# Experts after eight of sixteen counts, eleven expert weight buffers, and the third shared pair behind the experts

## What was changed

- Experts begin once eight counts are done; the other eight are made in the experts' first five steps (BESIDE).
- Of the shared part, pair 5 and downs 4 to 7 move behind the experts; the first downs move ahead of the ranks.
- Expert weights have eleven buffers. Six lie in the arena, where wq and wo were, and are loaded at the start; five are loaded ahead of the last store of rows. wq is loaded when expert 8 is done, wo when expert 10 is done, on the same SyncE queue, between pieces of w13 and w2.
- The experts' row transposes, middle transposes and downs have one PSUM bank each instead of two.
- VectorE splits six pieces between the experts, two before the first combine and two after it; GpSimd makes gathers 12 to 15 between scatters.

```diff
@@ -35,6 +35,8 @@
 TAIL = 12
 ZROW = E * CAP
 XB = (0, 1, 6, 7)
+GB, UB = (0, 1, 0, 0, 2, 6), (2, 3, 2, 1, 3, 7)
+NW, NL, GL = 11, 5, 12
 def mix_order():
...
@@ -62,15 +64,27 @@
 def shared_order():
-    steps = [("rank", 0), ("gate", 3), ("cum", 0), ("down", 0)]
-    rest = [("down", 1), ("down", 2), ("down", 3), ("up", 3), ("gate", 4), ("up", 4), ("gate", 5), ("up", 5)]
-    rest += [("down", t) for t in range(4, 8)]
-    for e, step in enumerate(rest):
-        steps += [("count", e), step]
-    return steps + [("count", e) for e in range(len(rest), E)]
+    steps = [("down", 0), ("down", 1), ("rank", 0), ("down", 2), ("cum", 0), ("down", 3)]
+    steps += [("count", e) for e in range(4)]
+    for e, step in enumerate([("gate", 3), ("up", 3), ("gate", 4), ("up", 4)]):
+        steps += [step, ("count", 4 + e)]
+    return steps
 SHARED = shared_order()
+BESIDE = {0: (8,), 1: (9, 10), 2: (11, 12), 3: (13, 14), 4: (15,)}
+
+
+def slot(e):
+
+    return e if e < NW else e - NW
+
+
+def later_bank(e):
+
+    return 4 if e % 2 == 1 and e < 8 else 7
+
+
 STEPS = B * AH // 2
...
@@ -201,25 +215,29 @@
         zeros = eoS[:, 0, :]
         upperf = eoS[:, 1, 0:P]
-        NW = 5
         place[0] = 6144
-        wgu = at([NW, KT, 2 * IE])
-        wd = at([NW, 2, D], IH)
+        EW = KT * 2 * IE + 2 * D
+        wgu, wd = [], []
+        for i in range(NL):
+            wgu.append(at([KT, 2 * IE]))
+            wd.append(at([2, D], IH))
+        for i in range(NW - NL):
+            x = arena[:, i * EW:(i + 1) * EW]
+            wgu.append(x[:, 0:KT * 2 * IE].rearrange("p (k n) -> p k n", k=KT))
+            wd.append(x[0:IH, KT * 2 * IE:EW].rearrange("p (j d) -> p j d", j=2))
         sw = sb("sw", [P, 2 * KT * IS + 3 * D])
         swg = sw[:, 0:KT * IS].rearrange("p (k n) -> p k n", k=KT)
         swu = sw[:, KT * IS:2 * KT * IS].rearrange("p (k n) -> p k n", k=KT)
         swd = sw[:, 2 * KT * IS:2 * KT * IS + 3 * D].rearrange("p (k n) -> p k n", k=3)
-        ysb = [xlnT[:, :, :].rearrange("p k t -> p (k t)").rearrange("p (t d) -> p t d", t=NT),
-               sw[:, 0:NT * D].rearrange("p (t d) -> p t d", t=NT)]
+        ysb = [work[:, i * NT * D:(i + 1) * NT * D].rearrange("p (t d) -> p t d", t=NT) for i in range(2)]
         AJ = AH // 2
-        early2 = work[:, 0:4096 + 4 * 512]
-        cT = early2[:, 0:AJ * AQ].rearrange("p (j q) -> p j q", j=AJ)
-        cQ = early2[0:96, AJ * AQ:AJ * AQ + 2 * AJ * P].rearrange("p (j t c) -> p j t c", j=AJ, t=2)
-        dT = early2[:, 3584:4608].rearrange("p (j k) -> p j k", j=AJ)
-        dK = early2[:, 4608:5632].rearrange("p (j c) -> p j c", j=AJ)
-        nT = early2[:, 0:AJ * D].rearrange("p (j d) -> p j d", j=AJ)
+        cT = work[:, 6144:6144 + AJ * AQ].rearrange("p (j q) -> p j q", j=AJ)
+        cQ = work[0:96, 7680:7680 + 2 * AJ * P].rearrange("p (j t c) -> p j t c", j=AJ, t=2)
+        dT = work[:, 6144:7168].rearrange("p (j k) -> p j k", j=AJ)
+        dK = work[:, 11264:12288].rearrange("p (j c) -> p j c", j=AJ)
+        nT = work[:, 6144:6144 + AJ * D].rearrange("p (j d) -> p j d", j=AJ)
         early = Pw[:, :, :].rearrange("p j d -> p (j d)")
         kv = early[:, 0:512].rearrange("p (t c) -> p t c", t=NT)
...
@@ -452,13 +473,23 @@
             sp.dma_start(swd[0:IS - 2 * P, 2, :], a["swd"][2 * P:IS, :]).then_inc(ld_ffn0, 16)
             sp.dma_start(swg[:, :, :], a["swg"].rearrange("(k p) n -> p k n", p=P)).then_inc(ld_sh, 16)
             sp.dma_start(swu[:, :, :], a["swu"].rearrange("(k p) n -> p k n", p=P)).then_inc(ld_sh, 16)
-            sp.dma_start(wq, a["wq"].rearrange("(h k) d -> k h d", k=P)).then_inc(ld_attn, 16)
-            sp.dma_start(wo, a["woT"].rearrange("(h k) d -> k h d", k=P)).then_inc(ld_attn, 16)
             sp.dma_start(kcqT, a["kcqT"].rearrange("(t q) n -> q t n", q=96)).then_inc(ld_attn, 16)
             sp.dma_start(qrT, a["qrT"].rearrange("r (h q) -> r h q", h=AH)).then_inc(ld_attn, 16)
             sp.dma_start(krT, a["krT"].rearrange("r (h c) -> r h c", h=AH)).then_inc(ld_attn, 16)
             sp.dma_start(kckv, a["kckv"].rearrange("k (h c) -> k h c", h=AH)).then_inc(ld_attn, 16)
+            def load_expert(e):
+                f = slot(e)
+                done = ld_we[f] if f < NL else ld_early
+                if e >= NW:
+                    sp.wait_ge(exd_mm, e - NW + 1)
+                gw, uw = (a[n][e, :, :].rearrange("(k p) n -> p k n", p=P) for n in ("wg", "wu"))
+                sp.dma_start(wgu[f][:, :, 0:IE], gw).then_inc(done, 16)
+                sp.dma_start(wgu[f][:, :, IE:2 * IE], uw).then_inc(done, 16)
+                sp.dma_start(wd[f], a["wd"][e, :, :].rearrange("(j p) n -> p j n", p=IH)).then_inc(done, 16)
+
+            for e in range(NL, NW):
+                load_expert(e)
             sp.wait_ge(zero_ready, 1)
             for y in ysum:
                 for t in range(NT + 1):
...
@@ -476,33 +507,29 @@
                     sp.wait_ge(wst_free, c - 1)
                 sp.dma_start(dst, src).then_inc(ld_w13[c % 2], 16)
-            def load_expert(e):
-                f = e % NW
-                if e >= NW:
-                    sp.wait_ge(exd_mm, e - NW + 1)
-                gw, uw = (a[n][e, :, :].rearrange("(k p) n -> p k n", p=P) for n in ("wg", "wu"))
-                sp.dma_start(wgu[:, f, :, 0:IE], gw).then_inc(ld_we[f], 16)
-                sp.dma_start(wgu[:, f, :, IE:2 * IE], uw).then_inc(ld_we[f], 16)
-                sp.dma_start(wd[:, f, :, :], a["wd"][e, :, :].rearrange("(j p) n -> p j n", p=IH)).then_inc(ld_we[f], 16)
-
             for g in range(B):
+                if g == B - 1:
+                    sp.wait_ge(mix_mm, MIX["back", 4 * B - 1])
+                    for e in range(NL):
+                        load_expert(e)
                 sp.wait_ge(xln_ready, 2 * g + 2)
                 sp.dma_start(xrows[g * S:(g + 1) * S, 0:D].rearrange("(t p) d -> p t d", p=P), xln[:, :, :],
                              ).then_inc(st_x, 16)
             sp.wait_ge(wgt_ready, 1)
             sp.dma_start(xrows[:, D:XW].rearrange("(t p) e -> p t e", p=P), wgt[:, :, :]).then_inc(st_x, 16)
-            sp.wait_ge(mix_mm, MIX["back", 4 * B - 1])
-            for e in range(NW):
-                load_expert(e)
             sp.wait_ge(kvr_ready, 1)
             load_split(0)
             load_split(1)
             for e in range(NW, E):
                 load_expert(e)
-                if e % 2 == 1:
-                    load_split((e - 1) // 2)
-            load_split(8)
-            load_split(9)
+            load_split(2)
+            sp.wait_ge(exd_mm, 9)
+            sp.dma_start(wq, a["wq"].rearrange("(h k) d -> k h d", k=P)).then_inc(ld_wq, 16)
+            load_split(3)
+            sp.wait_ge(exd_mm, NW)
+            sp.dma_start(wo, a["woT"].rearrange("(h k) d -> k h d", k=P)).then_inc(ld_wo, 16)
+            for c in range(4, 10):
+                load_split(c)
             for i in range(2):
                 sp.wait_ge(st_y[i], 16 * (E // 2))
...
@@ -743,24 +777,24 @@
                     pair_sums(u)
                 if u in AHEAD:
                     what, n = AHEAD[u]
-                    shared_in(n, *((swg, 0) if what == "gate" else (swu, 2)))
-
-
-            pe.wait_ge(mix_evac, len(MIX))
+                    shared_in(n, what)
+
             def shared_down(t):
                 pe.wait_ge(shm_ready, 3 * (t // 4) + 3)
-                pe.wait_ge(cumT_ready, 1)
-                if t >= 2:
+                if t >= 6:
                     pe.wait_ge(shd_add, t - 1)
+                elif t >= 4:
+                    pe.wait_ge(exo_ready, E)
                 for i in range(3):
                     m = min(P, IS - i * P)
-                    mm = pe.matmul(bank[4 + t % 2][:, 0:D], smid[0:m, i, t % 4 * P:(t % 4 + 1) * P], swd[0:m, i, :],
+                    mm = pe.matmul(bank[t if t < 4 else 4 + t % 2][:, 0:D], smid[0:m, i, t % 4 * P:(t % 4 + 1) * P], swd[0:m, i, :],
                                    start=i == 0, stop=i == 2)
                 mm.then_inc(shd_mm, 1)
             def rank_sums():
+                pe.wait_ge(mix_evac, len(MIX))
                 pe.wait_ge(sel_ready, B)
                 mm = pe.matmul(bank[4][:, 0:P], upper[:, :], selb[:, :, :].rearrange("p t e -> p (t e)"),
                                start=True, stop=True)
...
@@ -780,17 +814,17 @@
             def counts_spread(e):
                 pe.wait_ge(cumT_ready, 1)
-                for h, done in ((0, cnt_dve), (1, cnt_act)):
-                    if e > 0:
+                for h, done, bk in ((0, cnt_dve, 5 + e % 2), (1, cnt_act, later_bank(e))):
+                    if h == 1 and e > 8:
                         pe.wait_ge(done, e)
-                    pe.matmul(bank[6 + h][:, :], identf[0:E, e:e + 1].to_broadcast([E, P]), cumT[:, h * 512:(h + 1) * 512],
+                    elif e >= 2:
+                        pe.wait_ge(done, e - 1)
```

(164 more changed lines are left out.)

## The program it belongs to

```python
def _L0_ffn_ref(hidden_states, gate_w, w_gate, w_up, w_down, sw_gate, sw_up, sw_down):
    E, K, I = (16, 4, 176); IS = 352; CAP = 128
    scores = softmax(x @ gate_w.T)
    topk_w, topk_i = top_k(scores, K)
    ...
    slot = jnp.where(rank < CAP, rank, CAP)      # rank of a token among its expert's
    buf = jnp.full((E, CAP + 1), T).at[se, slot].set(tok)[:, :CAP]
    xg = xpad[buf]
    gact = silu(einsum('ech,ehi->eci', xg, w_gate))
    mid = gact * einsum('ech,ehi->eci', xg, w_up)
    eout = einsum('eci,eih->ech', mid, w_down) * wbuf[..., None]
    y = zeros((T + 1, h)).at[buf.reshape(-1)].add(eout.reshape(-1, h))[:T]
    shared = silu(x @ sw_gate) * (x @ sw_up) @ sw_down
    return y + shared
x = x + L0_xattn(ctx, layernorm(x))
x = x + L0_ffn(layernorm(x))
x = x + L1_xattn(layernorm(x), ctx)
x = x + L1_ffn(layernorm(x))
```

## The kernel as it stood

| | |
|---|---|
| median of 3 runs | 517.18 us (516.64 to 519.93) |
| the profiled execution | 516.9 us, span 515.1 us |
| TensorE busy | 453.8 us, 88% of the span |
| VectorE, ScalarE, GpSimd busy | 309.5, 268.8, 211.5 us |
| TensorE's share of the chain that ended last | 69% |
| DMA | 33.69 MB, mean 65 GB/s |

### Profiler output for the unedited kernel

One profiled execution on the slowest core, in us unless ns is written; L12 is line 12 of the kernel. 1 busy time (PEld: TensorE's weight loads), 2 busy tenths in 40 slices (PEclk: granted clock), 3 DMA queues, 4 the chain that ended last, 5 costly groups with the idle time before them and its releaser, 6 DMA issues.

```text
span 515.1 us, 9695 instructions
## 1 busy us (share of the span) xinstructions
PE 453.8 (88%) x3220; PEld 296.5 (58%) x3228; DVE 309.5 (60%) x954; ACT 268.8 (52%) x696; POOL 211.5 (41%) x369
## 2 busy tenths in 40 slices
PE   3898788897788798978899999999999999799995
PEld 2555455554544434555577666766776676466663
DVE  4887746557744556467462576466746738466563
ACT  1577667765633344323256666546626636425552
POOL 1685556655405034456440344333424414232331
PEclk9999999999989899789999999999999999999999
DMA  8998000000010562398945000000000000000000
GB/s 221 332 245 240 2 1 2 3 0 22 2 42 21 126 191 54 83 242 208 227 58 165 23 7 2 1 1 2 3 0 1 1 1 2 0 1 11 22 21 32
DMA packets 34577, 33.69 MB, mean 65 GB/s; under 512 B 5888, under 2 KB 32864, under 8 KB 34272
## 3 DMA queue, kind: packets, MB, share of 16 engines
q1 hardware_dynamic: 30224, 28.14, 19.3%
q0 software_dynamic: 3072, 4.33, 4.7%
q10 hardware_dynamic: 1232, 0.60, 0.5%
HBM read 26.44 MB, written 6.62 MB: 64 GB/s over the span
## 4 chain that ended last, share of the span: by engine, by line
PE 69%; DVE 13%; ACT 8%; issue 6%; POOL 2%; DMA 1%; ACTq 0%; DVEq 0%; POOLq 0%
PE bank L956 6%; PE bank L991 6%; PE bank L973 5%; PE bank L1006 5%; PE bank L820 5%; PE bank L1063 4%; PE bank L1019 4%; PE bank L634 4%; PE bank L710 3%; PE bank L595 3%; PE bank L844 2%; PE bank L1086 2%; DVE work L1519 2%; PE bank L654 2%; PE bank L758 2%
## 5 line engine op out<-in xcount | busy, mean ns | idle before, releaser
L1983 POOL TENSOR_SCALAR work<-work,R 128x256 f32<-128x256 f32 x128 | 59.0, 479 | 87.2 <-DVE R L1789 87.2
L1344 ACT ACTIVATE work<-bank,nmx 128x256 f32<-128x256 f32 x128 | 58.9, 472 | 46.8 <-DVE nmx L1778 46.7
L1921 POOL TENSOR_SCALAR work<-work,M 128x256 f32<-128x256 f32 x128 | 60.4, 487 | 38.8 <-DVE M L1519 38.6
L1519 DVE CUSTOM_DVE_ANT_0 work<-bank,Nw 128x256 f32<-128x256 f32 x128 | 46.5, 419 | 12.8 <-PE bank L602 12.4
L1778 DVE TENSOR_REDUCE nmx<-bank 128x2 f32<-128x512 f32 x64 | 41.1, 683 | 15.5 <-PE bank L991 15.5
L1153 ACT ACTIVATE bank<-bank 128x512 f32<-128x512 f32 x64 | 34.5, 584 | 23.1 <-PE bank L602 22.9
L634 PE MATMUL bank<-ident,work 128*128 128x128 f32 x256 | 36.8, 282 | 5.7 <-issue 5.4
L1160 ACT ACTIVATE work<-bank 128x512 f32<-128x512 f32 x64 | 35.5, 604 | 7.2 <-PE bank L634 7.2
L1783 DVE COPY arena<-bank 128x256 f32<-128x256 f32 x32 | 13.6, 424 | 42.0 <-PE bank L1006 42.0
L1972 POOL DMA_INDIRECT ysum<-eoS,idxs x16 | 28.0, 1750 | 26.1 <-ACT eoS L1266 20.6
L956 PE MATMUL bank<-arena,Nw 128*128 128x256 f32 x128 | 36.1, 405 | 1.5 <-ACT arena L1323 0.9
(11 more groups left out here) (215 smaller groups left out, 912.9 us busy)
## 6 DMA issues: line engine op xcount, KB each, us to landing
work<-in_wg SPq DMA_DIRECT2D x16, 176.0 KB
work<-in_wu SPq DMA_DIRECT2D x16, 176.0 KB
work<-in_wd SPq DMA_DIRECT2D x16, 176.0 KB
ysum<-eoS SPq DMA_DIRECT2D x18, 128.0 KB, 9.3
arena<-in_wq SPq DMA_DIRECT2D x1, 2048.0 KB, 11.0
arena<-in_woT SPq DMA_DIRECT2D x1, 2048.0 KB, 17.8
arena<-in_kcqT SPq DMA_DIRECT2D x1, 1536.0 KB, 20.3
Pw<-in_w13T SPq DMA_DIRECT2D x4, 352.0 KB, 5.7
```

Of the source, the lines that this page charges most:

```text
L1344: act.activation(E2[:, g % 2, t, h, :], bank[SB[(2 * g + h) % 3]][:, t * S:(t + 1) * S], ACT.Exp, bias=nmx[:, g % 2, t, h:h + 1], accum_ou ...
L1519: dve.tensor_tensor_reduce(L[:, i % 4, t, :], bank[XB[i % 4]][:, t * S:(t + 1) * S], maskN[:, g, t, :], 1.0, -3.4e38, ALU.add, ALU.max, M[ ...
L1921: pool.tensor_scalar(L[:, i % 4, t, :], L[:, i % 4, t, :], -1.0, M[:, i % 4, t:t + 1], ALU.mult, ALU.add).then_inc(d_ready, 1)
L1983: pool.tensor_scalar(E2[:, g % 2, t, h, :], E2[:, g % 2, t, h, :], R2[:, g % 2, t, h:h + 1], 1.0, ALU.mult, ALU.mult).then_inc(en2_ready, 1)
```

## Timing with the edit

Change in run time: +3.5%.

The changed kernel takes 536.0 us (median; 531.76 to 538.04) where the kernel before takes 517.11 us: a ratio of 1.0348, 95% interval 1.0295 to 1.0401. Compared once more, in a second set of runs, it is 1.0252 (1.0166 to 1.0338). Ratios leave disturbed runs out, so they can differ a little from the quotient of two medians. The profiled execution took 531.76 us, span 529.9 us, 14.8 us above the span of before.

A forecast was written before the change was run, and what follows sets the result against it. TensorE was taken to set the end where the change acts, between routing and attention. About 18 us won against 17 us lost gave about 1 us faster: 516 us, 8 times in 10 between 504 and 523.

The forecast's parts named there:

- gain of 18 us: Between routing and attention: idle time and slow clock won back on TensorE from selection, counts and expert weight waits, together about 18 us.
- loss of 17 us: At the experts: weight pieces queued behind wq and wo stall TensorE twice, each followed by a slow stretch, 17 us in all.
- that case near 501 us: SyncE queue: if pieces don't queue behind the big transfers, most of the 18 us stays, time near 501 us.
- two stalls of 6 to 7 us: TensorE among the experts, waiting for VectorE's pieces 3 and 4: 6 to 7 us each, plus about 2 us slow clock.
- the 9 to 11 of the forecast: SyncE queue: some 9 to 11 us until the piece behind wq or wo is there.
- 4 each time: Experts: TensorE can run about one and a half experts, 4 us, before needing VectorE's next product.
- The 8.0 us of waits for weights: Experts' first matmul: the five weight buffers cost 8.0 us of waits; with eleven, no expert should wait.
- slow matmuls: Experts' matmuls after a weight wait: four take 2.69 us instead of 1.19; three or four waits cost some 5 us more.
- the 3.0 us for the selection: TensorE's wait for the last selection: 3.0 us won, filled by shared downs.
- the 2.3 us in the counts: TensorE's idle time in the last counts: 2.3 us won.
- The case named for the slow side: Experts: both blocks last 11 us or more and scatters, sharing GpSimd with four late gathers, also hold experts: some 525 us.

## Looking back

### Why the prediction was wrong

The forecast was 516 us, 504 to 523, from a gain of 18 us and a loss of 17 us that nearly cancel. Measured were 536.0 us, 3.5% slower (2.5% in a second comparison).

**The main cause was in the forecast.** VectorE splits later weights, piece by piece, between the experts, and two of those pieces now stand behind the 2 MB transfers of wq and wo on the one SyncE queue. VectorE waits 10.25 and 10.68 us for them, and TensorE 9.8 and 7.1 us in turn. With pieces 3 to 5 issued ahead of the transfers, and nothing else changed, the ratio to the kernel before falls from 1.0348 (1.0252 in the second comparison) to 1.0009. With only the second transfer put behind its pieces it is 1.0084. With the transfers on ScalarE's queue, it is 1.0047. So the order on that queue accounts for most of what the change lost. Without it the change is still worth nothing, while the forecast put that case near 501 us: with the transfers on ScalarE's queue (521.07 us) the experts, with the work moved behind them added, end 6.2 us ahead of the kernel before in the profile, and 8.5 us are lost after them.

**The loss was mis-sized.** The forecast put two stalls of 6 to 7 us and 2 us of slow clock behind each: 17 us. TensorE waited 18.2 us in four waits. An early one of 1.1 us, for piece 2 behind the last expert weights, was not foreseen. The pieces behind wq and wo landed after 10.9 and 10.3 us, within the 9 to 11 of the forecast; it was the slack that it had wrong. TensorE ran on for 2.8 and 5.3 us after VectorE had stopped, not 4 each time, and once a piece was there, VectorE needed another 2.4 and 1.7 us until the tile that TensorE waited for was ready, which the forecast left out: 10.25 less 2.8 plus 2.4 makes the 9.8, and 10.68 less 5.3 plus 1.7 the 7.1. After the waits an expert's round ran at the lower of TensorE's two clock levels, 1.2 GHz (granted clock 0.50 from 238.5 to 243.4 us and 0.53 from 253.3 to 257.6), worth 2.6 and 2.0 us by the lines of the timeline. That is some 22.8 us instead of 17.

**The gain was about right at the experts' end.** The third shared pair (3.44 us) and four shared downs (5.40 us) were only moved behind the experts, so the 262.17 us at which the last expert ended compare with 264.18 as 271.0: 6.8 us lost. The chain that ended last of the changed kernel, then of the kernel before, where attention's first matmuls (L864) follow the experts directly:

```profile
262.17 3.44 PE bank L744 x8
...
268.36 5.40 PE bank L791 x24
```

```profile
264.18 2.75 PE bank L864 x32
```

With 22.8 us lost to the waits, some 16.0 us remain as won, against 18 forecast. The 8.0 us of waits for weights are gone, with slow matmuls worth some 4 us, not 5, because only two of the four waits were followed by any. Of the 3.0 us for the selection half came back as a wait of the shared downs for their own input, and the 2.3 us in the counts stayed. The rest of the remainder was not taken apart.

**The step that failed is that nothing behind the experts was put into the sum.** The forecast treated that work as moved, at no cost. But VectorE's splits of pieces 6 to 9 moved with it, onto the path: the loads of the scattered sums stand on the queue behind those of pieces 8 and 9, which wait until pieces 6 and 7 are split, and ScalarE does not write attention's weights before the tenth piece is split, because the kernel keeps both in the same tile. From the experts' end attention opens after 31.7 us, where before it was 19.2 and the moved 8.84: 3.6 us more. TensorE idles 3.96 us just before. Its first group of matmuls still takes 1.13 us; the next three, from 295.5 to 301.5 us, run at a granted clock of 0.50. Over attention's first 7.8 us that makes 0.57 instead of 1.00, as these stretches of the changed kernel and of the kernel before show:

```profile
293.80:301.60 7.80, 7.19 (x22) 4.29 (x24) 1.94 (x4) 3.30 (x8) 0.00 (x0) 0.57 0.00 0
```

```profile
283.40:291.20 7.80, 7.24 (x40) 4.55 (x40) 3.54 (x7) 4.80 (x14) 0.88 (x2) 1.00 0.00 0
```

The span from attention's start on is 4.3 us longer, some 3 us of which are the three groups of matmuls that take 2.0 us each instead of 1.06. So 6.8, 3.6 and 4.3 us make up the 14.8 by which the profiled spans differ. The forecast had them 1 us apart the other way: of the 15.8 us between, some 8 lie in this step, 5.8 in the loss and 2.0 in the gain. When, besides the order on the queue, the four pieces left the path, the ratio fell from 1.0009 to 0.9873 (511.21 us), and attention's first matmuls ran at full speed.

**The case named for the slow side was half right.** It wanted both blocks to last 11 us or more, which nearly came (10.9 and 10.3), and scatters that hold the experts as well, for 525 us. In the changed kernel the scatters hold TensorE for 0.6 us only, while it stands 18.2 us for VectorE. Once that wait is gone, the scatters appear: with the pieces ahead of wq and wo and none around the combine, ScalarE waits 14.7 us for output buffers, TensorE 6.2 for ScalarE. The cause is wq and wo again, on the DMA engines this time: loaded behind the experts instead, they leave waits of 9.0 and 1.1 us, and the stage from the first expert to the third shared pair takes 51.3 us instead of 58.3. The kernel then takes 507.5 us (ratio 0.9787). GpSimd's four late gathers, the single PSUM banks and the counts beside the experts were not tried alone.

**What stays open.** The account adds up the profiled execution, the shortest of four; by the medians the loss is 18.9 us and not 14.8. The other three took 534.7 to 538.0 us with a lower mean granted clock (0.952 to 0.958, against 0.965). What lowers it was not settled.

### What to carry to other kernels

A load that an in-order engine waits for must not stand behind a big one on the same queue: write down, for every piece, what is issued ahead of it and when its reader arrives, or give the big one a queue of its own. An engine that was never on the path can come onto it when work moves: list every engine's share of the work that is moved behind a stage, and what shares its memory. Take the next limit into account too: with the pieces in order, the same two transfers slowed the scatters, and placing them behind the experts took another 7.0 us off the stage.

### What the runs showed of the hardware

A 2 MB load slows the DMA of other queues: in the three runs with wq and wo among the experts and no long wait of VectorE, ScalarE waited 14.7 to 16.8 us for scatters to land, with both behind the experts 9.0 us. On another queue, the slowest 128 KB load beside the 2 MB landed within 6.5 us, where behind it on the same queue it took 10.3. After a wait of 4.0 us and one more group of matmuls at full speed, TensorE ran 6 us at the lower of its two clock levels, 1.2 GHz (granted clock 0.50), and lost some 3 us: in this stage the wait cost nearly its length again.
